# Mixing stage on sums and sums of squares over five pipeline steps

**Profile.** One profiled execution on the slowest core, in us unless ns is written; L12 is line 12 of the kernel. 1 busy time (PEld: TensorE's weight loads), 2 busy tenths in 40 slices (PEclk: granted clock), 3 DMA queues, 4 the chain that ended last, 5 costly groups with the idle time before them and its releaser, 6 DMA issues. The chain is left out here.

```text
span 3993.7 us, 78638 instructions
## 1 busy us (share of the span) xinstructions
PE 3404.4 (85%) x23650; PEld 2385.5 (60%) x23650; DVE 2989.5 (75%) x8415; ACT 1949.5 (49%) x4364; POOL 1538.9 (39%) x1969
## 2 busy tenths in 40 slices
PE   1799999999999788888857895999997788888887
PEld 0466666666666344444427895888886455555554
DVE  3688888888888466666648991878444888888885
ACT  1444444444444466666633342212222676777774
POOL 0345444454444555555520002323331334434433
PEclk9999999999999999999988997989998677777777
DMA  9211111111111255555559996566675334434431
GB/s 211 63 56 56 57 58 58 56 56 55 58 58 54 72 160 143 155 153 148 157 134 260 320 284 186 148 164 177 159 171 167 122 124 142 143 120 146 143 122 43
DMA packets 743686, 515.01 MB, mean 129 GB/s; under 512 B 364168, under 2 KB 695072, under 8 KB 740384
## 3 DMA queue, kind: packets, MB, share of 16 engines
q1 hardware_dynamic: 729104, 481.19, 43.5%
q0 software_dynamic: 9600, 29.37, 2.1%
q10 hardware_dynamic: 4752, 1.50, 0.2%
HBM read 307.29 MB, written 221.38 MB: 132 GB/s over the span
## 5 line engine op out<-in xcount | busy, mean ns | idle before, releaser
L617 PE MATMUL banks<-wgu,f_xT 128*128 128x352 f32 x2048 | 641.9, 467 | 27.3 <-ACT f_xT L561 23.6
L617 PEld LDWEIGHTS banks<-wgu,f_xT 128*128 128x128 f32 x2048 | 380.0, 190 | 251.5 <-issue 59.0
L921 PE MATMUL banks<-p_xT,wqkv 128*128 128x512 f32 x768 | 386.3, 633 | 40.9 <-DVE p_y L778 27.0
L635 PE MATMUL banks<-wd,f_hT 128*128 128x256 f32 (+1 forms) x1536 | 377.5, 387 | 2.6 <-ACT f_hT L585 2.6
L1144 PE MATMUL banks<-l_win,l_band 128*64 128x64 f32 x4096 | 301.2, 335 | 76.9 <-DMA l_band<-bands_d 55.6
L1144 PEld LDWEIGHTS banks<-l_win,l_band 128*64 128x64 f32 x4096 | 299.4, 168 | 78.5 <-issue 78.5
L635 PEld LDWEIGHTS banks<-wd,f_hT 128*128 128x128 f32 (+1 forms) x1536 | 280.7, 189 | 98.7 <-issue 42.5
L776 DVE SCALAR_TENSOR_TENSOR p_y<-banks,taps,p_y 128x511 f32<-128x511 f32 x320 | 237.2, 741 | 133.3 <-ACT p_y L845 127.7
L590 ACT COPY f_dn<-banks 128x256 f32<-128x256 f32 x128 | 47.8, 373 | 516.7 <-PE banks L635 516.7
L1663 DVE BATCH_NORM_STATS2 m_bn<-m_X 128x6 f32<-128x64 f32 x2048 | 268.7, 224 | 22.2 <-DMA m_X<-loc_d 16.3
L921 PEld LDWEIGHTS banks<-p_xT,wqkv 128*128 128x128 f32 x768 | 138.7, 199 | 203.4 <-issue 140.3
(11 more groups left out here) (232 smaller groups left out, 7886.4 us busy)
## 6 DMA issues: line engine op xcount, KB each, us to landing
loc_d<-l_loc SPq DMA_DIRECT2D x16, 2048.0 KB, 13.4
s_qk<-qkT_d SPq DMA_DIRECT2D x64, 512.0 KB, 6.3
m_X<-loc_d SPq DMA_DIRECT2D x64, 512.0 KB, 6.6
bands_d<-taps_d SPq DMA_DIRECT2D x4, 4096.0 KB, 39.5
f_x<-in_hidden_states SPq DMA_DIRECT2D x128, 128.0 KB, 2.1
xnT_d<-f_xT SPq DMA_DIRECT2D x128, 128.0 KB, 1.9
f_keep<-in_hidden_states SPq DMA_DIRECT2D x128, 128.0 KB, 2.0
acc_d<-f_dn POOLq DMA_DIRECT2D x128, 128.0 KB, 2.1
```

The costliest lines, as they stand in the source:

```text
L617: ins = t.matmul(psum[2 + 2 * m + half][:, 0:GH], xT[:, b, 2 + k, :], c["wgu"][:, k, at:at + GH], start=k == 0, stop=k == 1)
L635: ins = t.matmul(psum[1][:, 0:D], hT[0:w, b, k, :], c["wd"][0:w, k, :], start=k == 0, stop=k == 5)
L921: ins = t.matmul(banks[:, p % 2, :], c["wqkv"][:, k, i // 2, (i % 2) * P:(i % 2 + 1) * P], xT[:, b, k, :], start=k == 0, stop=k == 1)
```

**Starting point.**

| Part of the page or the trace | PE | VectorE | ScalarE | GpSimd |
|---|---|---|---|---|
| busy, share of the span | 85% | 75% | 49% | 39% |
| busy us in 2800 to 3000 us (scan), clock 0.99 | 197.27 | 99.04 | 43.90 | 61.48 |
| busy us in 3700 to 3900 us (mixing), clock 0.75 | 167.54 | 177.09 | 144.67 | 81.99 |

**Task.**

```python
def head_stats(x):
    mean = x.mean(-1)
    var = ((x - mean[..., None]) ** 2).mean(-1)
    am = jnp.abs(x).mean(-1)
    l2 = jnp.sqrt((x * x).sum(-1))
    return jnp.stack([mean, var, am, l2], -1).mean(2)
...
stats = jnp.concatenate([head_stats(t) for t in (local_short, local_long, delta_out, v_direct)], -1)
gate_in = jnp.concatenate([hidden_states, stats], -1)
logits = (jax.nn.gelu(gate_in @ Wg1 + bg1, approximate=False) @ Wg2 + bg2) / jax.nn.softplus(logit_temp)
p = jax.nn.softmax(logits, -1)
p = jnp.clip(p, PROB_FLOOR, None)
p = p / p.sum(-1, keepdims=True)
pw = p[:, :, None, :]
o = pw[..., 0:1] * local_short + pw[..., 1:2] * local_long + pw[..., 2:3] * delta_out + pw[..., 3:4] * v_direct
...
o = o + (static[None, None, :] * res_gate)[..., None] * local_short
og_stats = jnp.concatenate([head_stats(o), head_stats(v_direct)], -1)
og_in = jnp.concatenate([hidden_states, og_stats], -1)
og = jax.nn.sigmoid(jax.nn.gelu(og_in @ Wog1 + bog1, approximate=False) @ Wog2 + bog2)
o = o * og[:, :, :, None]
o = rmsnorm(o, norm_w)
return o.reshape(B, L, -1) @ Wo
```

**Patch.** The mixing stage no longer uses `bn_stats`. For the two convolution paths and for the mixed output, ScalarE squares 1,024 elements per partition at once and VectorE reduces the elements and their squares, one instruction each; variance comes from the two sums. For the delta path the scan makes the sums, the sums of squares (GpSimd, by repeated halving) and the absolute sums (ScalarE), and writes them to device memory. For the values GpSimd makes both sums inside the mixing stage. The pipeline goes from lags 0 to 3 to lags 0 to 4, and each engine's list is put in a new order.

```diff
+def fold(eng, chain, x, w, out, done):
+
+
+    src, half = x.rearrange("p (g e) -> p g e", e=DV), DV // 2
+    while half > 1:
+        chain.link(eng.tensor_tensor(w[:, :, 0:half], src[:, :, 0:half], src[:, :, half:2 * half], ALU.add))
+        src, half = w, half // 2
+    last = eng.tensor_tensor(out, w[:, :, 0].rearrange("p (k h) -> p k h", h=H), w[:, :, 1].rearrange("p (k h) -> p k h", h=H), ALU.add)
+    if done is None:
+        chain.link(last)
+    else:
+        last.then_inc(done, 1)
...
+            def sums(n, j):
+                b = j % 2
+                for g in range(2):
+                    pool.wait_ge(o_taken[g], NQ * n + NQ)
+                    if g == 0 and (not isinstance(n, int) or n >= TPS):
+                        pool.wait_ge(ds_out[j], (n - j) * 32)
+                    pool.sem_inc(fence_pool, 1)
+                    x = o[:, b, g, :, :].rearrange("p q c -> p (q c)")
+                    if not isinstance(n, int) or 2 * n + g >= 1:
+                        pool.wait_ge(o_summed, 2 * n + g)
+                    if g == 0:
+                        sum_chain.begin(pool, n)
+                    sum_chain.link(g_.tensor_tensor(squared[:, :], x, x, ALU.mult))
+                    fold(g_, sum_chain, x, part[:, :].rearrange("p (g e) -> p g e", e=DV // 2), ds[:, j, g, :, 0:H], None)
+                    fold(g_, sum_chain, squared[:, :], squared[:, :].rearrange("p (g e) -> p g e", e=DV), ds[:, j, g, :, H:2 * H], o_summed)
+                sum_chain.end()
+
+            pipeline(pool, N, [(0, gather), (0, scale), (1, sums)], ways=4)
...
+                            dve.wait_ge(o_abs, 2 * NQ * (n - 1))
+                            dve.wait_ge(o_summed, 2 * (n - 1))
...
+            def absolute(g, q):
+                def f(n, j):
+                    if g == 0 and q == 0 and (not isinstance(n, int) or n >= TPS):
+                        act.wait_ge(ds_out[j], (n - j) * 32)
+                    act.wait_ge(o_taken[g], NQ * n + q + 1)
+                    ready(act, o_abs, 2 * NQ * n + 2 * q + g - 1 if not isinstance(n, int) else max(0, 2 * NQ * n + 2 * q + g - 1))
+                    s_.activation(junk[:, g, :], o[:, j % 2, g, q, :], ACT.Abs,
+                                  accum_out=ds[:, j, g, q, 2 * H:2 * H + 1]).then_inc(o_abs, 1)
+                return f
...
-                stages += [(late, state(1, (q - 1) % NQ)), (0, values(0, q)), (0, state(0, q)), (0, values(1, q))]
+                stages += [(late, state(1, (q - 1) % NQ)), (late, absolute(0, (q - 1) % NQ)), (0, values(0, q)),
+                           (0, state(0, q)), (late, absolute(1, (q - 1) % NQ)), (0, values(1, q))]
...
-            pipeline(sp, B, [(0, load), (4, load_acc), (5, store)], 4)
+            unrolled(B, [(0, load), (1, load_x), (4, load_acc), (6, store)], 4)
...
+            def value_sums(n, b):
+                here(pool, X_in, n, b, 80)
+                past(pool, Z["fe_ready"], n, 2)
+                past(pool, Z["fe_turned"], n, 2)
+                pool.sem_inc(Z["fence_pool"], 1)
+                b2 = b % 2
+                g.tensor_copy(s1[:, b2, DELTA, :].rearrange("p (j h) -> p j h", h=H), ds[:, b, :, 0:H])
+                g.tensor_copy(s2[:, b2, DELTA, :].rearrange("p (j h) -> p j h", h=H), ds[:, b, :, H:2 * H])
+                g.tensor_copy(fe[:, b2, :, 4 * DELTA + 2:4 * DELTA + 3], ds[:, b, :, 2 * H:]).then_inc(Z["d_taken"], 1)
+                x = X[:, b, VAL, :, :].rearrange("p j c -> p (j c)")
+                past(pool, Z["vs_ready"], n, 1)
+                ch = chains["values"]
+                ch.begin(pool, n)
+                ch.link(g.tensor_tensor(sqv[:, :], x, x, ALU.mult))
+                fold(g, ch, x, part[:, :].rearrange("p (g e) -> p g e", e=DV // 2), s1[:, b2, VAL, :].rearrange("p (j h) -> p j h", h=H), None)
+                fold(g, ch, sqv[:, :], groups(sqv[:, :]), s2[:, b2, VAL, :].rearrange("p (j h) -> p j h", h=H), Z["vs_ready"])
+                ch.end()
...
-            pipeline(pool, B, [(0, moments_in), (2, scale_heads), (1, moments_out)], 4)
+            pipeline(pool, B, [(0, value_sums), (4, scale_heads)], 4)
...
-            def stats(k):
-
-                def f(n, b):
-                    if k == 0:
-                        here(dve, X_in, n, b, 64)
-                        past(dve, Z["ss_ready"], n, 1)
-                    for j in range(TPS):
-                        for h in range(H):
-                            ins = v.bn_stats(bn[:, (k * TPS + j) * H + h, :], path(b, k, j)[:, h, :])
-                    if k == VAL:
-                        ins.then_inc(Z["bn_done"], 1)
...
+            def sums(n, b):
+                here(dve, X_in, n, b, 80)
+                past(dve, Z["fe_ready"], n, 2)
+                for k in (SHORT, LONG):
+                    v.tensor_reduce(s1[:, b % 2, k, :].rearrange("p (j h) -> p h j", h=H),
+                                    X[:, b, k, :, :].rearrange("p h (j e) -> p h j e", j=TPS), AX.X, ALU.add).then_inc(Z["sx_ready"], 1)
+
+            def square_sums(n, b):
+                for k in (SHORT, LONG):
+                    dve.wait_ge(Z["sq_ready"], 2 * n + k + 1)
+                    v.tensor_reduce(s2[:, b % 2, k, :].rearrange("p (j h) -> p h j", h=H),
+                                    sqx[:, k, :].rearrange("p (h j e) -> p h j e", h=H, j=TPS), AX.X, ALU.add).then_inc(Z["s_ready"], 1)
...
+                ch.link(v.scalar_tensor_tensor(m2[:, :, :], s1[:, b2, :, :], -1.0 / DV, s1[:, b2, :, :], ALU.mult, ALU.mult))
+                ch.link(v.tensor_tensor(m2[:, :, :], m2[:, :, :], s2[:, b2, :, :], ALU.add))
+                for k, of_k in ((0, s1[:, b2, :, :]), (1, m2[:, :, :]), (3, l2[:, :, :])):
+                    ch.link(v.tensor_reduce(fe[:, b2, :, k::4].rearrange("p j t -> p t j"),
+                                            of_k.rearrange("p t (j h) -> p t j h", h=H), AX.X, ALU.add))
...
+            def mixed_sums(n, b):
+                past(dve, Z["fo_ready"], n, 2)
+                past(dve, Z["f_ready"], n, 2)
+                v.tensor_reduce(s1o[:, b % 2, :], groups(o[:, b, :, :].rearrange("p j c -> p (j c)")), AX.X,
+                                ALU.add).then_inc(Z["os1_ready"], 1)
+                dve.wait_ge(Z["osq_ready"], n + 1)
+                v.tensor_reduce(s2o[:, b % 2, :], groups(sqo[:, :]), AX.X, ALU.add).then_inc(Z["os_ready"], 1)
...
-            pipeline(dve, B, [(0, stats(0)), (2, features2), (0, stats(1)), (1, logits), (0, stats(2)), (0, stats(3)),
-                              (1, weights), (2, gate), (1, combine), (0, features), (1, combine_rest), (3, finish)], 4)
+            pipeline(dve, B, [(1, features), (3, features2), (2, weights), (2, combine), (0, sums), (1, logits), (0, square_sums),
+                              (2, mixed_sums), (3, gate), (4, finish)], 4)
...
+            def norms(n, b):
+                act.wait_ge(Z["s_ready"], 2 * n + 2)
+                act.wait_ge(Z["vs_ready"], n + 1)
+                act.wait_ge(Z["d_taken"], n + 1)
+                past(act, Z["fe_ready"], n, 1)
+                s.activation(l2[:, :, :], s2[:, b % 2, :, :], ACT.Sqrt).then_inc(Z["l2_ready"], 1)
+
+            def norms2(n, b):
+                act.wait_ge(Z["os_ready"], n + 1)
+                past(act, Z["fo_ready"], n, 1)
+                s.activation(l2o[:, :], s2o[:, b % 2, :], ACT.Sqrt).then_inc(Z["ol2_ready"], 1)
+
+            def squares(n, b):
+                here(act, X_in, n, b, 80)
+                for k in (SHORT, LONG):
+                    past(act, Z["s_ready"], n, 1, 2)
+                    s.activation(sqx[:, k, :], X[:, b, k, :, :].rearrange("p j c -> p (j c)"), ACT.Square).then_inc(Z["sq_ready"], 1)
...
+            def square_mixed(n, b):
+                act.wait_ge(Z["mixed"], n + 1)
+                past(act, Z["os_ready"], n, 1)
+                s.activation(sqo[:, :], o[:, b, :, :].rearrange("p j c -> p (j c)"), ACT.Square).then_inc(Z["osq_ready"], 1)
...
-            pipeline(act, B, [(3, take_of), (2, take_fo), (0, absolute(0)), (2, gelu2), (1, exp_logits), (2, exp_gate),
-                              (0, absolute(1)), (0, norms), (0, take_fe), (0, gelu), (1, absolute2), (1, norms2)], 4)
+            pipeline(act, B, [(1, norms), (3, norms2), (0, squares), (0, absolute(0)), (1, take_fe), (3, take_fo), (1, gelu), (3, gelu2),
+                              (0, absolute(1)), (4, take_of), (2, square_mixed), (1, exp_logits), (3, exp_gate), (0, absolute(2)),
+                              (2, absolute2)], 4)
...
-            pipeline(pe, B, [(2, hidden2), (2, gate), (3, output), (0, hidden), (0, hidden_stats), (0, logit), (2, turn_of)], 4)
+            pipeline(pe, B, [(1, hidden), (3, hidden2), (1, turn_fe), (3, turn_fo), (4, turn_of), (1, hidden_stats), (3, hidden2_stats),
+                             (4, output), (1, logit), (3, gate)], 4)
```

(148 more changed lines are left out.)

190 lines of the change are left out of this document (57 added, 133 removed).

**Forecast.** The prediction took one loop through the engines' lists to bound the mixing stage, 30.5 us a sequence. About 100 us for 32 steps, 12 for the scan and 5 for filling gave 4004 + 117, about 4120 us, range 4010 to 4200.

**Outcome.** The edit cost 3.9% of the run time.

The changed kernel takes 4160.95 us (median of four runs, 4148.33 to 4163.66) against 4006.2 us for the kernel before in the same comparison: a ratio of 1.0386, 95% interval 1.0339 to 1.0433. It is slower by 155 us.

The account below looks back on a forecast made before the run.

Parts of the forecast that it names:

- The forecast's loop of 31 us: Mixing stage: logits through VectorE, TensorE, ScalarE and output matmuls to the next logits; 31 us, taken as 30.5 a sequence.
- The middle term: Mixing loop after VectorE's features: TensorE's turning and starting hidden sums, 4 us, then ScalarE's table load, passes and copies, 6 us.
- GpSimd's power and scaling: Mixing stage, behind the gate: power, 3.1 us, and scaling run beside the loop and end just as early.
- filling a fifth one: Mixing pipeline: the added fifth step fills for some 5 us.
- VectorE's savings: Mixing stage: VectorE's work falls from 24 to about 22 us a sequence, but it waits for logits, so off the path.
- the strongest rival: Mixing stage, from the follow-up runs: VectorE work slowed beside GpSimd lengthened the step, some 3 us; no chance given.
- The step that failed: Scan: bound by TensorE, it hides its added sums except after the last block, about 12 us.

**Why the prediction was right.**

**The main cause is the order of the engines' lists in the mixing stage.** In the two profiled executions, which differ by 168 us, the stage takes 1024.6 us instead of 915.9 us, 109 us more, and a step in its middle 30.7 us instead of 27.2 us. The step is a loop: the logits release VectorE's reductions and features, these TensorE's turning and hidden sums, these ScalarE's Gelu passes, absolute passes and copies, these the output matmuls, and the next logits stand behind those. With the same work on every engine, and only VectorE's and ScalarE's lists in another order, the kernel took 4071.3 us instead of 4161.0 us, the stage 947.1 us and the step 28.3 us: 77.5 of the 108.7 us were order. What the other 31 us of the stage are, no run shows.

**The forecast's loop of 31 us, taken as a step of 30.5 us, was right.** In one step of 30.7 us after the change VectorE takes 11.7 us from the logits to the end of the features (12.5 us forecast), TensorE and ScalarE 11.5 us from there to the end of the copies (10 us forecast), and the output and the logits 7.6 us (8.5 us forecast). That these three misses cancel is luck. The middle term was short because the four hidden-sum matmuls (two products in two passes) ran in 3.78 us, about 0.95 us each, where the median of one was 0.59 us before; TensorE had waited for VectorE's features before them, and its granted clock was 0.50. GpSimd's power and scaling, said to end just as early, ended 0.5 us after VectorE's features in that step (3617.86 and 3617.32 us). About 100 us were forecast for the steps and 5 us for filling a fifth one, and the stage as a whole grew by 109 us.

**VectorE's savings are off the path, as forecast, but VectorE saved nothing.** The forecast had its work fall from 24 to 22 us a step; it rose to 25.6 us, because its operations on two tiles wait for GpSimd's value sums. Without those sums it is 21.2 us, and the step is 30.7 us all the same. So slowed VectorE work was the strongest rival, and it is not what lengthened the step. It costs time where it falls on the loop: with VectorE's reductions moved ahead of the logits, leaving the value sums out takes the kernel from 4154.2 to 4068.2 us and the step from 30.7 to 28.1 us.

**One arm of the loop was missing.** The forecast led from the logits to the features through VectorE alone. A second arm of nearly the same length leads through ScalarE: exponentials, eight absolute passes, a table load of 1.28 us, square roots. With VectorE's reductions moved out of the loop the features waited 2.6 us a step for those square roots, their last operation fell beside GpSimd's value sums (1.70 instead of 0.41 us), and the step stayed at 30.7 us (4154.2 us, 7 us less). ScalarE's order alone brought 60 us (4100.9 us), and both orders 90 us.

**The step that failed: "The scan is bound by TensorE and hides its sums, except after the last block, about 12 us".** In the profiles the scan ended 41 us later, and 19 us more passed until the first mixing instruction: 60 us instead of 12. With GpSimd's sums taken out of the scan the kernel took 4118.2 us, 43 us less, the scan ended 33 us earlier (20 to 32 us by its own length, which varies between profiles) and the hand-over fell by 10 us. TensorE was busy nearly all the time there, but not bound to stay so: beside the sums one of VectorE's inversion steps took 1.98 us instead of 0.40 us, TensorE was idle 30.7 of 570 us instead of 20.0 us, and its granted clock was lower, 0.89 instead of 0.93 in the first 300 us and 0.96 instead of 0.98 after them. That the sums cost the time is shown; how much of it goes through VectorE and how much through the clock is not. The other 9 us of the hand-over were not tried; the first mixing instruction then waits for the load of the scan's sums.

**The deeper pipeline fills longer and drains faster.** The first power comes 76.2 us behind the first mixing instruction instead of 57.0. Without GpSimd's value sums it comes after 63.2 us, and with VectorE's list reordered too after 68.0 instead of 80.6 us, so some 13 of the 19 us are that a first sequence has to wait for those sums. At the end three short steps of 26, 19 and 20 us, instead of one, give this back: the stage is 32 steps of 30.72 us and 42 us, where it was 32 of 27.18 us and 46 us.

So the mixing stage was forecast within 4 us (109 instead of 105 us), and the scan with its hand-over missed by 48 us. The profiles differ by 168 us, the medians by 155 us, where 117 us were forecast; the range held the result because it reached 80 us above the forecast, not because the scan was accounted for.

**What to carry to other kernels.**

In a software pipeline of engines that run their lists in order, add up the chain from one step's late result back to itself, through every engine's list and along every arm, before counting busy time: here 4.4 us of VectorE work a step could be taken away without any effect on the step, while a new order of two lists brought 90 us. Look for pieces whose inputs are there early but that stand behind a wait on the loop, and move them into the idle time ahead of that wait; two arms of like length have to be cut together (VectorE's new order was worth 7 us alone and 30 us on top of ScalarE's). Work put on an idle engine beside a stage that is bound by another is not free for that reason alone: here sums on GpSimd cost a scan bound by TensorE, with its hand-over, 43 us.

**What was not expected of the hardware.**

A VectorE operation on two tiles in SBUF waited for the end of the GpSimd sum that ran beside it. In the changed kernel, in order of time, VectorE first:

```profile
3618.20 0.17 DVE L1770 TENSOR_REDUCE m_sm<-m_pr 128x4 f32<-128x16 f32 x1
...
3618.62 1.53 DVE L1772 TENSOR_TENSOR m_pr<-m_pr,m_sm 128x16 f32<-128x16 f32 x1
...
3620.40 1.12 DVE L1776 TENSOR_TENSOR m_c<-m_c,m_pr 128x16 f32<-128x16 f32 x1
...
3618.23 1.89 POOL L1696 TENSOR_TENSOR m_sqv<-m_X 128x1024 f32<-128x1024 f32 x1
3620.20 1.28 POOL L175 TENSOR_TENSOR m_part<-m_X 128x512 f32<-128x512 f32 x1
```

The product on 16 elements (L1772) ends at 3620.15 us, just as GpSimd's squares end (3620.12 us), and the next (L1776) at 3621.52 us, as the first halving ends (3621.48 us); without the value sums both take 0.175 us in the mean. The reduction, with one input, keeps its 0.17 us. The Trainium skill, page "SBUF — State Buffer", section "SBUF: two separate sides", says that of a VectorE operation with two SBUF inputs and a GpSimd operation that reads SBUF, whichever starts first holds a shared pair of ports for its whole instruction and the other waits. These ends agree with it.

It does not hold beside every GpSimd instruction. The power takes 2.91 us and reads its input from SBUF, and three operations of VectorE's features (L1741, L1742, L1747) read two tiles each; the 45 of them that began beside a power from 3300 to 3900 us took 0.21 to 0.23 us. Why the power does not hold them up is not shown.

The second surprise is how long TensorE's clock stayed low after two short waits. In the scan TensorE waited 1.84 us for VectorE until 2761.36 us and 1.95 us until 2770.17 us, and was granted half its clock (0.50, the 1.2 GHz level) in each stretch of 5 us from 2770 to 2790 us, though it was busy in nearly all of them. In the kernel before, TensorE waited 2.93 us until 2745.59 us, and its clock was 0.89 over the 30 us from 2730 to 2760 us. What decides between the two is not shown.
